# A decoder with routed experts: scatters of the second token rows, order of the last loads, and the closing joins

## What was changed

- For the last four samples the row and its tail are copied to a second buffer (ScalarE the row, GpSimd the tail), and GpSimd sends both scatters one behind the other. The samples before them keep the second scatter that waits for the first.
- The early loads of the last step are issued tile by tile, each tile's rows ahead of its weights; before, the weights of all early tiles went first.
- The own rows of the last six samples stay in SBUF: they aren't saved, and their fetch brings two rows per token instead of three.
- The fetches of the last three samples are issued in the turn of sample 5 instead of sample 12.
- In the join of an even sample VectorE makes both additions; of an odd one GpSimd makes the first, as before. The norm's last step is one ScalarE operation with scale and bias, for which VectorE makes the bias in one operation on one column.

The planner's durations and conditions for these parts are changed along with them and are left out here.

```diff
+TWIN = range(B - 4, B)
+DONE = range(B - 6, B - 4)
...
+KEPT = range(B - NS, B)
...
 def early_turns():
-    for kinds in (("load up", "load down"), ("rows",)):
-        yield from ((what, x) for x in range(NT) for what in kinds if early(what, x))
+    yield from ((what, x) for x in range(NT) for what in ("rows", "load up", "load down") if early(what, x))
...
 def join_turns():
...
                 yield "add", n + 1
             yield "join", n
-            if n == SEEN - 1:
-                yield from (("fetch", m) for m in range(SEEN, B))
             if n > lo:
                 yield "finish", n - 1
+            if n == SEEN - 8:
+                yield from (("fetch", m) for m in range(SEEN, B))
         yield "finish", hi - 1
...
+        def twin_rows(n):
+            lo = (NS - 2) * 5 * D + (n - TWIN[0]) * XW
+            return slot_rows[:, :, :, :].rearrange("p s a b -> p (s a b)")[:, lo:lo + XW]
+        def own_rows(n):
+            return X6[:, slot(n), 0:D] if n in KEPT else join_rows(n)[:, 2 * D:3 * D]
...
+        def own_here(k, n):
+            k.wait_ge(fetched[n], 16)
+            if n in KEPT:
+                k.wait_ge(emptied[U[n]["b2"].at], U[n]["b2"].out)
         def dve_join(k):
             e = k.e
             for what, n in join_turns():
                 v, rows_ = mv2[:, n % 8, :], join_rows(n)
-                x6 = rows_[:, 2 * D:3 * D]
+                x6 = own_rows(n)
                 if what == "join":
-                    k.wait_ge(halved, n + 1)
+                    if n % 2:
+                        k.wait_ge(halved, n // 2 + 1)
+                    else:
+                        own_here(k, n)
+                        k.after(k.step(e.tensor_tensor(x6, x6, rows_[:, 0:D], ALU.add)))
                     if n > 7:
                         k.wait_ge(out_ready, n - 7)
                     e.tensor_tensor(x6, x6, rows_[:, D:2 * D], ALU.add).then_inc(joined, 1)
...
                     e.tensor_scalar(v[:, 8:9], v[:, 7:8], 1e-5, None, ALU.add).then_inc(var6, 1)
                 elif what == "finish":
                     k.wait_ge(root6, n + 1)
-                    e.tensor_scalar(x6, x6, v[:, 6:7], v[:, 7:8], ALU.subtract, ALU.mult).then_inc(out_ready, 1)
+                    e.tensor_scalar(v[:, 6:7], v[:, 6:7], v[:, 7:8], -1.0, ALU.mult, ALU.mult).then_inc(centred, 1)
...
         def act_router(k):
             for n in range(B):
                 act_copy(k, U[n]["x6T"], x6T[:, :, :])
+                if n in TWIN:
+                    k.wait_ge(vector[slot(n)], count(VECTOR, n, "normed", 6))
+                    for m in DONE:
+                        k.wait_ge(vector[slot(m)], count(VECTOR, m, "normed", 6))
+                    k.e.copy(twin_rows(n)[:, 0:D], X6[:, slot(n), 0:D]).then_inc(twinned, 1)
...
+        def act_join(k):
+            for what, n in join_turns():
+                if what == "finish":
+                    v, x6 = mv2[:, n % 8, :], own_rows(n)
+                    k.wait_ge(centred, n + 1)
+                    k.e.activation(x6, x6, ACT.Identity, scale=v[:, 7:8], bias=v[:, 6:7]).then_inc(out_ready, 1)
...
+        def pool_scatter(k, n, i, rows_):
+            k.e.indirect_dma_start(xs_d, bass.IndirectOffsetOnAxis(ap=idx[:, n, i:i + 1], axis=0), rows_,
+                                   None).then_inc(scattered[slot(n)], 16)
+        def pool_direct(k, n):
+            if n >= NS:
+                k.wait_ge(scattered[slot(n)], sent(n - NS))
+            k.e.tensor_copy(X6[:, slot(n), D:D + 1], k_("dest")[:, 2 * n:2 * n + 1]).then_inc(directed, 1)
         def pool_router(k):
             for n in range(B):
-                yield
-                yield
+                if n in TWIN:
+                    pool_direct(k, n)
+                    for m in DONE:
+                        k.wait_ge(vector[slot(m)], count(VECTOR, m, "normed", 6))
+                    k.e.tensor_copy(twin_rows(n)[:, D:D + 1], k_("dest")[:, 2 * n + 1:2 * n + 2]).then_inc(twin_tail, 1)
+                yield
+                yield
+                if n in TWIN:
+                    k.wait_ge(picked, 2 * n + 1)
+                    k.e.tensor_copy(twin_rows(n)[:, D + 1:XW], mx8[:, n, 1:2]).then_inc(twin_tail, 1)
                 yield
                 k.wait_ge(zeroed, 16 * len(zero_parts))
                 k.wait_ge(idx_ready, n + 1)
-                if n >= NS:
-                    k.wait_ge(scattered[slot(n)], sent(n - NS))
-                k.e.tensor_copy(X6[:, slot(n), D:D + 1], k_("dest")[:, 2 * n:2 * n + 1]).then_inc(directed, 1)
+                if n not in TWIN:
+                    pool_direct(k, n)
                 k.wait_ge(directed, n + 1)
-                k.e.indirect_dma_start(xs_d, bass.IndirectOffsetOnAxis(ap=idx[:, n, 0:1], axis=0), X6[:, slot(n), :],
-                                       None).then_inc(scattered[slot(n)], 16)
+                pool_scatter(k, n, 0, X6[:, slot(n), :])
+                if n in TWIN:
+                    k.wait_ge(twinned, n - TWIN[0] + 1)
+                    k.wait_ge(twin_tail, 2 * (n - TWIN[0]) + 2)
+                    pool_scatter(k, n, 1, twin_rows(n))
                 yield
                 for t in step_at(n):
                     yield
         def pool_second(k):
-            for n in range(B):
+            for n in range(TWIN[0]):
                 k.wait_ge(scattered[slot(n)], sent(n) - 16)
                 k.e.tensor_copy(X6[:, slot(n), D:D + 1], k_("dest")[:, 2 * n + 1:2 * n + 2]).then_inc(redirected, 1)
                 k.e.tensor_copy(X6[:, slot(n), D + 1:XW], mx8[:, n, 1:2]).then_inc(redirected, 1)
                 k.wait_ge(redirected, 2 * n + 2)
-                k.e.indirect_dma_start(xs_d, bass.IndirectOffsetOnAxis(ap=idx[:, n, 1:2], axis=0),
-                                       X6[:, slot(n), :], None).then_inc(scattered[slot(n)], 16)
+                pool_scatter(k, n, 1, X6[:, slot(n), :])
                 yield
         def pool_join(k):
             for what, n in join_turns():
-                if what == "add":
+                if what == "add" and n % 2:
                     rows_ = join_rows(n)
-                    x6 = rows_[:, 2 * D:3 * D]
-                    k.wait_ge(fetched[n], 16)
+                    x6 = own_rows(n)
+                    own_here(k, n)
                     k.e.tensor_tensor(x6, x6, rows_[:, 0:D], ALU.add).then_inc(halved, 1)
...
 def sp_bias(k):
-                k.e.dma_start(token_rows(n)[:, 2 * D:3 * D], X6[:, slot(n), 0:D]).then_inc(saved[slot(n)], 16)
+                if n not in KEPT:
+                    k.e.dma_start(token_rows(n)[:, 2 * D:3 * D], X6[:, slot(n), 0:D]).then_inc(saved[slot(n)], 16)
...
         def sp_join(k):
             for what, n in join_turns():
                 if what == "fetch":
                     k.wait_ge(tab_ready, len(STEPS))
-                    k.wait_ge(saved[slot(n)], 16 * (turn(n) + 1))
+                    many = 2 if n in KEPT else 3
+                    if n not in KEPT:
+                        k.wait_ge(saved[slot(n)], 16 * (turn(n) + 1))
                     for x in range(tiles_of(n)):
                         k.wait_ge(ys_stored[HOME["store"][x][0]], 16 * HOME["store"][x][2])
-                    k.e.dma_start(join_rows(n), token_rows(n)).then_inc(fetched[n], 16)
+                    k.e.dma_start(join_rows(n)[:, 0:many * D], token_rows(n)[:, 0:many * D]).then_inc(fetched[n], 16)
                 elif what == "finish":
                     k.wait_ge(out_ready, n + 1)
-                    k.e.dma_start(rows_of(out, n), join_rows(n)[:, 2 * D:3 * D]).then_inc(stored, 16)
+                    k.e.dma_start(rows_of(out, n), own_rows(n)).then_inc(stored, 16)
```

More of the change, by code:

```diff
@@ L250, in plan_router @@
     for n in range(B):
-        yield piece(0.25, [(n, "x6T")], [("A", 0.36, (n, "x6T"))], [(n, "done", 1)], True)
+        twin = n in TWIN
+        yield piece(0.25, [(n, "x6T")], [("A", 0.36, (n, "x6T")), *[("p", 0.4, None), ("a", 0.5, None)] * twin],
+                    [(n, "done", 1), *[(m, "done", 1) for m in DONE] * twin], True)
         yield piece(0.37, [(n, "lg")], [("D", 0.2, (n, "lg")), ("D", 0.4, None), ("A", 0.21, None)])
-        yield piece(work=[("D", 2.05, (n, "routed"))], needs=[("f", n - 2, "gT")] * (n > 1))
-        yield piece(0.4, [(n, "rank")], [("D", 0.78, (n, "rank")), ("P", 1.16, None), ("Q", 0.5, None),
-                                         ("L", 2.4, (n, "half sent"))])
+        yield piece(work=[("D", 2.05, (n, "routed")), *[("p", 0.2, None)] * twin], needs=[("f", n - 2, "gT")] * (n > 1))
+        yield piece(0.4, [(n, "rank")], [("D", 0.78, (n, "rank")), ("P", 1.9 if twin else 1.16, None), ("Q", 0.5, None),
+                                         ("L", 2.4, (n, "sent" if twin else "half sent"))])
         for t in step_at(n):
@@ L358, in plan_bias @@
         yield piece(0.13, [(n, "gT")], [("A", 0.33, (n, "gT"))], [(n, "routed")], True)
```

(24 more changed lines are left out.)

## What the kernel has to compute

```python
def _L1_ffn_ref(x, gate_w, gate_b, w1, b1, w2, b2):
    xf = x.reshape(b * t, c)
    probs = jax.nn.softmax(xf @ gate_w + gate_b, axis=-1)
    gates, expert_idx = jax.lax.top_k(probs, K)                  # K = 2 of E = 8
    h = jax.nn.relu(jnp.einsum('nc,ech->neh', xf, w1) + b1)
    expert_out = jnp.einsum('neh,ehc->nec', h, w2) + b2
    weights = jnp.einsum('nk,nke->ne', gates, jax.nn.one_hot(expert_idx, E))
    return jnp.einsum('ne,nec->nc', weights, expert_out).reshape(b, t, c)
...
x = _layernorm(x + _L1_ffn_ref(x, ...), axis=-1)
```

## Where the time went without the edit

| what | before |
| --- | --- |
| time, median of 3 runs | 983.55 us (981.83 to 983.62) |
| profiled execution: time, span | 984.84 us, 983.0 us |
| busy share of TensorE matmul, VectorE, ScalarE, GpSimd | 88%, 64%, 49%, 30% |
| chain that ended last | PE 59%, DVE 19%, ACT 7%, issue 6%, DMA 5%, POOL 2% |
| hardware DMA queue | 91.48 MB, 27.5% of 16 engines |

### Its profile

How to read it: one execution, slowest core, us unless ns; L and a number is a source line. 1 busy time by engine, 2 the same in 40 slices (tenths; PEclk the granted TensorE clock), 3 DMA queues, 4 the chain that set the end, 5 groups by cost and what they waited for, 6 DMA issues and landing times.

```text
span 983.0 us, 19689 instructions
## 1 busy us (share of the span) xinstructions
PE 868.5 (88%) x7316; PEld 688.0 (70%) x7316; DVE 629.5 (64%) x1868; ACT 483.5 (49%) x1127; POOL 298.2 (30%) x478
## 2 busy tenths in 40 slices
PE   3569898999999989989989999999999999949970
PEld 2446677668777756767767777777877888849960
DVE  4998776785857577875757776587884555400055
ACT  1335445554655564454565544666635456425530
POOL 4423323211342215340212432241331122402255
PEclk9679999999999999999999999999999999979995
DMA  9996000000000000000000020330321145899983
GB/s 314 394 340 213 2 1 12 12 7 12 23 28 29 23 1 23 22 23 6 12 7 22 12 97 35 109 119 13 88 76 46 37 131 165 263 341 332 354 296 117
DMA packets 35950, 102.07 MB, mean 104 GB/s; under 512 B 4984, under 2 KB 20352, under 8 KB 35296
## 3 DMA queue, kind: packets, MB, share of 16 engines
q1 hardware_dynamic: 32448, 91.48, 27.5%
q0 software_dynamic: 3408, 9.34, 2.5%
HBM read 87.27 MB, written 33.08 MB: 122 GB/s over the span
## 4 chain that ended last, share of the span: by engine, by line
PE 59%; DVE 19%; ACT 7%; issue 6%; DMA 5%; POOL 2%; SPq 1%; POOLq 0%; ACTq 0%; DVEq 0%
PE ps L719 41%; PE ps L724 7%; PE ps L731 5%; PE ps L795 3%; DMA xs_d<-X,idx 2%; DVE PT L1118 2%; DVE stat L1059 2%; ACT PT L1473 2%; ACT slot_rows L1473 1%; PE ps L862 1%; DVE sm L1075 1%; DVE PT L1083 1%; PE ps L1020 1%; DMA KB<-xs_d 1%; DMA slot_rows<-ys_d 1%
## 5 line engine op out<-in xcount | busy, mean ns | idle before, releaser
L1649 POOL TENSOR_TENSOR stat<-stat,mhalf 128x1 f32<-128x1 f32 x112 | 67.1, 600 | 292.9 <-DVE stat L1061 292.8
L719 PE MATMUL ps<-wall,slot_rows 128*128 128x256 f32 (+1 forms) x448 | 132.1, 423 | 11.6 <-ACT KB L1500 9.1
L719 PEld LDWEIGHTS ps<-wall,slot_rows 128*128 128x128 f32 x448 | 79.0, 192 | 36.2 <-issue 23.0
L724 PE MATMUL ps<-cst,PT 128*128 128x128 f32 x512 | 73.5, 280 | 15.3 <-DVE PT L1118 4.2
L1118 DVE TENSOR_REDUCE PT<-ps 128x8 f32<-128x1024 f32 x64 | 75.3, 1220 | 12.5 <-PE ps L731 12.4
L731 PE MATMUL ps<-KB 32*128 32x128 f32 (+1 forms) x2048 | 76.9, 287 | 7.1 <-DVE PT L1118 2.4
L731 PEld LDWEIGHTS ps<-KB 32*128 32x128 f32 (+1 forms) x2048 | 64.9, 190 | 25.7 <-issue 20.5
L719 PE MATMUL ps<-wgu,slot_rows 128*128 128x352 f32 x256 | 82.1, 473 | 0.8 <-ACT slot_rows L1435 0.6
L719 PEld LDWEIGHTS ps<-slot_rows,wall 128*128 128x128 f32 x640 | 75.8, 193 | 8.5 <-issue 4.0
L719 PE MATMUL ps<-slot_rows,wall 128*128 128x128 f32 x640 | 79.6, 279 | 1.8 <-DVE KB L1179 0.9
L724 PEld LDWEIGHTS ps<-cst,PT 128*128 128x128 f32 x512 | 58.8, 143 | 31.0 <-issue 16.2
(11 more groups left out here) (242 smaller groups left out, 1804.0 us busy)
## 6 DMA issues: line engine op xcount, KB each, us to landing
EW<-moe_w SPq DMA_DIRECT2D x25, 514.0 KB
EW<-moe_w SPq DMA_DIRECT2D x25, 512.0 KB
PT<-moe_w SPq DMA_DIRECT2D x11, 514.0 KB
PT<-moe_w SPq DMA_DIRECT2D x11, 512.0 KB
wall<-wts SPq DMA_DIRECT2D x1, 4104.0 KB, 20.2
slot_rows<-ys_d SPq DMA_DIRECT2D x10, 384.0 KB, 8.0
work<-xs_d SPq DMA_DIRECT2D x27, 129.0 KB
KB<-ys_d SPq DMA_DIRECT2D x6, 384.0 KB, 7.8
```

Of the source, the lines that this page charges most:

```text
L719: last = k.e.matmul(o, a, b, start=(i == 0), stop=(i == len(pairs) - 1))
L724: last = k.e.transpose(ps[:, u.at, c * P:(c + 1) * P], src[:, c * P:(c + 1) * P], ident)
L1649: return k.e.tensor_tensor(v[:, 7:8], v[:, 8:9], mhalf[:, :], ALU.pow)
```

## Forecast, written ahead of the run

The prediction took waiting on transfers, then TensorE, to bound the last expert stage. From 983.5 us it subtracted 9 for TensorE's gap and 4.5 for the tail, giving 970 us, with a range of 961 to 979.

## Timing with the edit

About level: a run takes 0.24% less time than it did.

| what | before | after |
| --- | --- | --- |
| time, median of 20 runs | 982.12 us (979.55 to 985.82) | 979.74 us (977.37 to 982.40) |
| ratio, 95% interval | 1 | 0.9976 [0.9965, 0.9986] |
| profiled execution: time, span | 984.84 us, 983.0 us | 977.83 us, 976.0 us |
| hardware DMA queue | 91.48 MB | 89.91 MB |

The change makes the kernel faster by 2.4 us (1.4 to 3.4). The two profiled executions are 7 us apart, since one lies high among its runs and the other low. Part of that has nothing to do with the change: in stretches that the change doesn't reach, the trace of the kernel before has TensorE granted its lower clock (1.2 of 2.4 GHz) for part of the time, 0.83 and 0.91 being means over the windows. These windows are of the kernel before (the columns are those of the earlier trace rows); the changed kernel has 1.00 in both.

The account below looks back on a forecast made before the run.

Parts of the forecast that it names:

- the gap: Start of the last expert stage: TensorE goes on almost without a gap, 9 us kept of its 11.26 us idle time.
- the tail: End of the kernel: moving the last fetch up in the queue and lighter joins on GpSimd should give 4.5 us.
- The moved additions and the ScalarE hop: Joins: VectorE gains one small operation and ScalarE one hop per sample, taken with fewer fetches and saves as zero in sum.
- The feared loss: Last expert stage: transfers pace all twenty tiles, 0.8 us more each, taking back 16 us and giving some 986 us.

## Looking back

### Why the prediction was wrong

The forecast was 970 us in a range of 961 to 979, and the kernel takes 979.74 us: faster, as forecast, but by 2.4 us instead of 13.5. The main cause is that TensorE's wait at the start of the last expert step was shortened by less than half: its waits after the last sample's ranking fell from 13.3 us (11.3 for rows, 2.0 for weights) to 7.4 us (6.3 for rows), and from that ranking to the last matmul the kernel gained 5.25 us in the traces. Of the 11.1 us that are missing, the gap accounts for 3.75, the tail for 3.3 and a loss ahead of the gap for 1.9; 2.1 stay open.

- **The gap: 9 us of an 11.26 us wait were to be kept, "almost without a gap".** This is the step that failed most: the forecast left some 2 us to the weights that would start behind the rows. That the rows came late because they queued behind 4 MB of weights was right: with the weights put first again, and the second scatter still sent at once, TensorE waited 11.45 us as before; and the scatter, which had run beside them, took 4.71 us instead of 7.17 when they were held back. But rows and weights share one supply. With rows first, the second tile's rows stood behind the first tile's weights and ended a further wait of 5.57 us; with all rows first, TensorE waited 4.2 us for the weights and later 3.1 us for the rows of a later tile, and the kernel took 982.33 us. The old order had used the wait for the scatter to bring in weights; in the new one the weights stand behind row loads that wait for the scatter, and go out 3 us later after the last ranking (271 GB/s from 860 to 865 before, 137 GB/s with the change). The clock wasn't won back either: with both kernels the first sixteen matmuls after the wait took about 3.6 us instead of 1.95, at a granted clock of about 0.65 after (865 to 875), that is mostly at the lower of the two levels, having stood still before.
- **The tail: 4.5 us from the earlier last fetch and lighter joins.** It gave 1.2 us. The last fetch did move up, from 15.4 to 7.6 us after the last matmul, but what that removed on VectorE were waits of 2.1 and 0.6 us: with the old joins and the late fetch put back, the tail was 2.06 us longer. Behind the fetch stands VectorE's own work, some 25 us of joins at 1.55 us each (1.52 before), so the end depends on when that work starts. And it started late: the change raised the planned landing time of a fetch from 2.4 to 6.0 us, and in the planned order GpSimd's addition for sample 1 came behind one more result store, so that VectorE stood for 6.1 us. With that number put back the tail became 2.7 us shorter and the kernel took 977.78 us, against 979.12 for the change timed beside it, with intervals that overlap.
- **The moved additions and the ScalarE hop, taken as zero in sum.** For the joins this held: with all first additions on GpSimd the kernel took 980.43 us, no better, and VectorE's step moved by 0.03 us.
- **What was not in the sum.** Between the ranks of samples 12 and 15 the changed kernel lost 1.9 us, in every trace of it: 1.3 us of new waits for ScalarE, whose cause isn't settled, and 0.6 us more of TensorE's time for the same 617 matmuls in another order. The forecast read the change as touching only the last expert stage.
- **The feared loss,** transfers that slow all twenty tiles, didn't come: a tile kept its 3.74 us on TensorE, and the transfers sustained 395 to 407 GB/s for 40 us, more than the 351 GB/s at which the forecast took them to be full.

These terms give 5.25 + 1.20 - 1.93 = 4.5 us for the two traces, and the medians 2.4 us. What takes the other 2 us isn't shown. A wait of 1.2 to 3.1 us for a later tile's rows, seen in four traces of variants but in neither trace of the change, would fit, but both traces of the change are from its shorter executions. The second scatter buffer alone, with the weights first as before, shortened nothing of TensorE's wait for rows (11.45 us against 11.26); what the new order of the loads would earn without the buffer wasn't tried.

### What to carry to other kernels

A wait ended by one transfer can hide the next: before counting a gap as won, ask what else must have landed by then, in which order it was issued, and whether the old order used the gap to fetch it. A late fetch is worth only the wait that it causes on the engine that works behind it; the start of that engine's run and its own work bound the rest. In a kernel whose engines follow a planned order, a changed estimate reorders instructions elsewhere, so compare that order before giving a stage's time to the operation that was meant to change it.

### What the runs showed of the hardware

- One core's transfers, mostly weights read from HBM, ran at 395 to 407 GB/s for 40 us (865 to 905 in the changed kernel), with TensorE full from 880 on. The Trainium skill's "HBM Reference" (Specifications (TRN2)) gives about 358 GB/s for each core when both cores of a pair stream, and about 425 GB/s for one alone; the trace lies above the first and below the second, one core being in use.
- A full DMA share doesn't mean that nothing more goes through: the share was 1.04 at 352 GB/s in the kernel before (900 to 905) and 1.03 at 402 GB/s in the same stretch after.
- In the kernel before, VectorE's addition of 128x256 took 0.42 us (at 954.40) beside a GpSimd operation on one column (954.25 to 954.91), and 0.94 us (at 952.36) while GpSimd made an addition of the same size (952.17 to 953.01).
